# Weighted scatter of a graph kernel: two of eight edge tiles summed on TensorE instead of one

## The chip, the cores and the metric

The kernel runs on one core of a Trainium2 chip, as one program. The metric is the device time in microseconds of one execution; it was taken three times for the kernel before. Lower is better.

## What is computed

The reference chains four graph layers over 12,500 nodes with 32 features and 212,500 edges: an edge-wise tensor product, a weighted scatter sum followed by a 32x32 product, a mean over neighbours, and three spline convolutions. The change touches the second layer alone. It gathers a feature row for each edge, weighs it and adds it to another node's row:

```python
gathered = x[cols] * vals[:, None]
z = jax.ops.segment_sum(gathered, rows, num_segments=x.shape[0])
return z @ weight
```

Here `rows` is the edge list `src` (unsorted), `cols` is `dst` (sorted) and `vals` is `edge_weight`.

## The kernel before

The work of this layer is `stage_scatter` (line 1460). The edges are padded to 208 groups (`NG`) of 1024, each group being eight tiles (`J`) of 128 edges, one edge for each partition. A loop of 52 trips (`TRIPS`) unrolls four groups (`U`); it runs inside a loop of passes, of which this input needs one. There is one instruction stream for each engine, written by hand, and semaphores order them.

For each group m:

- SyncE (SP) loads the relative positions, eight windows of the feature table (`win`) and the line of source indices (`line`), some groups ahead.
- VectorE (DVE) makes the 0/1 matrix `placeT` (line 1680). TensorE (PE) multiplies it with the windows and so draws one feature row for each of the 1024 edges into PSUM: `drawn_ps`, 256 columns of the bank `sc_shared` (line 1734, "draw" below).
- DVE compares the indices of the *next* group with each other (`compare`, lines 1621 to 1644: `same`, `before`, `later`, `move`, `row`). The result is a row number for each edge, in which every node is named once for each tile.
- DVE weighs the drawn rows: `msg = drawn_ps * nrm_all` (line 1690).
- Seven tiles (`SENT`) are **sent**. PE adds up edges with the same node inside a tile by `same` x `msg` into `totals`, 32 columns for each tile of the same bank (line 1744, "totals" below). ScalarE (ACT) copies `totals` to `acc` (line 1599). GpSimd (POOL) adds the rows to tables in DRAM, one indirect DMA for each tile (line 1580), turning through four tables. A DMA to a table waits for the one before it on that table.
- One tile (`BANKED`) is **banked**. Node number n is split into an owner partition and a key, n = 100 x owner + key. DVE makes the 0/1 matrices `owner` [128, 128] and `hot` [128, 100] (lines 1684 and 1686) and the wide product `wide[e, key, c] = hot[e, key] * msg[e, c]`, 3200 columns (line 1694, "wide product" below). PE multiplies `owner` with `wide` and accumulates over all groups in the seven other PSUM banks, six of 512 columns and one of 128 (line 1712, "banked product" below). It does so one group later, between the draw and the totals.

What couples the engines: the draw of a group waits for `kept`, that is for ACT's copy of the totals of the group before, since both lie in one bank. `compare` waits for the totals of the group before (line 1630), and its last step for `flushed`, which POOL raises inside its sends (line 1643). So DVE and PE can run some two groups ahead of POOL, and no further.

At the end of the stage the last banked product follows, ACT and DVE copy the seven banks to `h`, POOL waits for its last DMAs, and a barrier opens the next stage. Every other stage is the same in both kernels.

Of the kernel before, what the change touches and what calls it, by code (L numbers as in the profile page):

```python
# [9 lines left out]
ALU = mybir.AluOpType  # L10
# [4 lines left out]
P = 128  # L15
J = 8
# [77 lines left out]
def bc(ap, shape, axis):  # L94
    return ap.unsqueeze(axis).broadcast_to(shape)
# [1364 lines left out]
def stage_scatter(nc, ctx, table, srcf_d, rel_d, sums_d, z, iota_c, idx_all, nrm_all, base_all, passes_all):  # L1460

    m_ = Maker(nc, ctx)
    BANKED = 1
    SENT = J - BANKED
    ROUND = 1.5 * 2 ** 23
    SENTS = SENT * C
# [14 lines left out]
    part = m_.sb("sc_part", [P, NG, BANKED])  # L1484
    key = m_.sb("sc_key", [P, NG, BANKED])
    hot = [[m_.sb(f"sc_hot{b}_{i}", [P, NB]) for i in range(BANKED)] for b in range(2)]
    owner = [[m_.sb(f"sc_owner{b}_{i}", [P, P]) for i in range(BANKED)] for b in range(2)]
    wide = [[m_.sb(f"sc_wide{b}_{i}", [P, NB, C]) for i in range(BANKED)] for b in range(2)]
    lower = m_.sb("sc_lower", [P, P])
    spare = m_.sb("sc_spare", [P, 1])  # L1490
# [10 lines left out]
    win_loaded = [m_.sem(f"sc_win_loaded{b}") for b in range(U)]  # L1501
    scattered = [m_.sem(f"sc_scattered{k}") for k in range(TABLES)]
    (shaped, setup, blank, started, based, placed, drawn, floated, compared, steps, rows_ready, weighed, picked, widened, widened2,
     totalled, kept, flushed, moved, asked, summed) = (m_.sem("sc_" + n) for n in (
        "shaped", "setup", "blank", "started", "based", "placed", "drawn", "floated", "compared", "steps", "rows_ready", "weighed",
        "picked", "widened", "widened2", "totalled", "kept", "flushed", "moved", "asked", "summed"))
    STEPS = 4
    rel_v = rel_d.rearrange("(g t e) -> g t e", t=J, e=P)
    line_v = srcf_d.rearrange("(g e) -> g e", e=GROUP)
# [8 lines left out]
    with nc.Block() as block:  # L1518
# [69 lines left out]
        @block.scalar  # L1588
        def _(act):
            act.sem_inc(kept, 1)  # L1590
            act.sem_inc(widened2, 1)
            passes = passes_of(act)
            with act.Fori(0, passes) as p:
                with act.Fori(0, TRIPS) as it:
                    for b in range(U):
                        m = act.snap((p * TRIPS + it) * U + b + 1)
                        act.wait_ge(totalled, m + 1)
                        act.wait_ge(flushed, m)
                        act.activation(acc[b][:, :, :].rearrange("p t c -> p (t c)"), totals, ACT.Copy).then_inc(kept, 1)  # L1599
                        for i in range(1, BANKED):  # L1600
                            act.wait_ge(picked, (m + 1) * (2 * BANKED))
                            act.wait_ge(summed, m)
                            for c in range(C):
                                ins = act.activation(wide[b % 2][i][:, :, c], hot[b % 2][i][:, :], ACT.Copy,
                                                     scale=msg[b % 2][:, SENT + i, c:c + 1])
                            ins.then_inc(widened2, 1)
            act.wait_ge(summed, passes * NG + 2)
            for i in range(BANKS // 2):
                act.activation(z[:, :, :].rearrange("p b c -> p (b c)")[:, 512 * i:512 * i + 512], bank[i][0:NP, :], ACT.Copy)

        @block.vector
        def _(dve):
# [35 lines left out]
            for b in range(2):  # L1648
                for i in range(BANKED):
                    chain.do(dve.memset(wide[b][i][:, :, :], 0.0))  # L1650
                    chain.do(dve.memset(owner[b][i][:, :], 0.0))
            dve.sem_inc(based, 1)  # L1652
            dve.sem_inc(widened, 1)
# [17 lines left out]
            with dve.Fori(0, passes) as p:  # L1671
                with dve.Fori(0, TRIPS) as it:
                    for b in range(U):
                        trip = dve.snap(p * TRIPS + it)
                        m = dve.snap(trip * U + b + 1)
                        group = dve.snap(it * U + b)
                        tile = bass.ds(group, 1)
                        s = b % 2
                        dve.wait_ge(rel_loaded[b], dve.snap(trip + 1) * 16)
                        dve.tensor_scalar(placeT[s][:, :], rel[b][:, :], node[:, 0:1], None, ALU.is_equal).then_inc(placed, 1)  # L1680
                        dve.wait_ge(summed, m)
                        dve.wait_ge(widened, m)
                        for i in range(BANKED):
                            dve.tensor_scalar(owner[s][i][:, :], iota_c[:, 0:P], part[:, tile, i], None, ALU.is_equal)\
                               .then_inc(picked, 1)
                            dve.tensor_scalar(hot[s][i][:, :], iota_c[:, 0:NB], key[:, tile, i], None, ALU.is_equal)\
                               .then_inc(picked, 1)
                        compare(group + 1, (b + 1) % U, uses(trip, b, 1), s, dve.snap(m + 1))
                        dve.wait_ge(drawn, m + U)
                        dve.tensor_tensor(msg[s][:, :, :], drawn_ps.rearrange("p (j c) -> p j c", c=C),  # L1690
                                          bc(nrm_all[:, bass.ds(group * J, J)], [P, J, C], 2), ALU.mult).then_inc(weighed, 1)
                        dve.wait_ge(weighed, m)
                        dve.wait_ge(picked, (m + 1) * (2 * BANKED))
                        dve.tensor_tensor(wide[s][0][:, :, :], bc(hot[s][0][:, :], [P, NB, C], 2),
                                          bc(msg[s][:, SENT, :], [P, NB, C], 1), ALU.mult).then_inc(widened, 1)
                dve.wait_ge(placed, (p + 1) * NG + U)
                dve.tensor_scalar(node[:, :], node[:, :], float(WT), None, ALU.add).then_inc(moved, 1)
                dve.tensor_scalar(base_sb[:, :], base_sb[:, :], float(WT), float(DUMP), ALU.add, ALU.min).then_inc(moved, 1)
                dve.wait_ge(moved, 2 * p + 4)
            dve.wait_ge(summed, passes * NG + 2)  # L1700
            for i in range(BANKS // 2, BANKS):
                width = min(512, ALL - 512 * i)
                dve.tensor_copy(z[:, :, :].rearrange("p b c -> p (b c)")[:, 512 * i:512 * i + width], bank[i][0:NP, 0:width])

        @block.tensor
        def _(pe):
            def banked(s, start=False, stop=False):

                for i in range(BANKED):
                    for n in range(BANKS):  # L1710
                        width = min(512, ALL - 512 * n)
                        ins = pe.matmul(bank[n][:, 0:width], owner[s][i][:, :],  # L1712
                                        wide[s][i][:, :, :].rearrange("p b c -> p (b c)")[:, 512 * n:512 * n + width],
                                        start=start, stop=stop and i == BANKED - 1)
                    if start:
                        break
                ins.then_inc(summed, 1)

            pe.sem_inc(drawn, U)
            pe.sem_inc(totalled, 1)  # L1720
            pe.wait_ge(blank, U)
            pe.wait_ge(based, 1)
            banked(1, True)
            passes = passes_of(pe)
            with pe.Fori(0, passes) as p:
                with pe.Fori(0, TRIPS) as it:
                    for b in range(U):
                        trip = pe.snap(p * TRIPS + it)
                        m = pe.snap(trip * U + b + 1)
                        s = b % 2  # L1730
                        pe.wait_ge(placed, m + U)
                        pe.wait_ge(win_loaded[b], pe.snap(trip + 1) * (16 * J))
                        pe.wait_ge(kept, m)
                        pe.matmul(drawn_ps, placeT[s][:, :], win[b][:, :, :].rearrange("p t c -> p (t c)"),
                                  start=True, stop=True).then_inc(drawn, 1)
                        pe.wait_ge(picked, m * (2 * BANKED))
                        pe.wait_ge(widened, m)
                        if BANKED > 1:
                            pe.wait_ge(widened2, m)
                        banked((b + 1) % 2)  # L1740
                        pe.wait_ge(compared, m + U)
                        pe.wait_ge(weighed, m)
                        for j in range(SENT):
                            ins = pe.matmul(totals[:, C * j:C * j + C], same[(b + 1) % 2][:, j, :],  # L1744
                                            msg[s][:, j, :], start=True, stop=True)
                        ins.then_inc(totalled, 1)
            pe.wait_ge(widened, passes * NG + 1)
            if BANKED > 1:
                pe.wait_ge(widened2, passes * NG + 1)
            banked(1, stop=True)  # L1750

def stage_scattered_product(nc, ctx, sums_d, weight, x, z, part, ident):
# [435 lines left out]
```

## Time and profile before

| | us |
|---|---|
| median of 3 runs | 14038.33 |
| lowest and highest | 14035.38 and 14039.08 |
| the profiled execution's own time | 14062.99 |
| its span in the profile | 14061.3 |

| engine | busy share of the span |
|---|---|
| PE | 73% |
| DVE | 53% |
| ACT | 58% |
| POOL | 72% |

These shares are over all stages. The scatter stage is the stretch from about 2737 to 5894 us, 22% of the span. In the trace a float32 matmul of the program appears as two MATMUL records with two LDWEIGHTS records, so seven matmuls read "x14".
### The profile page before, as it was taken

How to read it: one execution, taken by the hardware profiler on the slowest of the kernel's cores; microseconds unless marked ns; L12 is line 12 of the kernel's file. 1: busy time of each engine (PE TensorE's matmuls, PEld its weight loads, DVE VectorE, ACT ScalarE, POOL GpSimd, SP SyncE). 2: the span in 40 equal slices, each digit the busy share in tenths (PEclk: the TensorE clock that was granted, in tenths of full speed). 3: DMA queues.
4: the chain of work that ended last, by engine and by line, in shares of the span. 5: the costliest groups of instructions: out<-in, count | busy, mean ns of one | idle time of the engine just before them, and what ended most of it. 6: DMA issues, size and time to landing. Idle time of an engine off the chain costs nothing. (4 is left out here: it accounts for less than half of the span.)

```text
span 14061.3 us, 300000 instructions
## 1 busy us (share of the span) xinstructions
PE 10310.1 (73%) x77117; PEld 6168.4 (44%) x77117; DVE 7459.3 (53%) x21255; ACT 8115.5 (58%) x30517; POOL 10130.1 (72%) x9210
## 2 busy tenths in 40 slices
PE   1888888777777777599996666666666666666666
PEld 1444444444444444378884333334333333333333
DVE  4888888855555555455553333334333334333333
ACT  3444444300000000077776888886988886988887
POOL 1666666588888888677775777775777775777775
PEclk5999999877777777689998999998999998999998
DMA  3333333333333333300001111111111111111111
GB/s 113 69 69 69 69 69 69 62 44 43 44 43 43 44 43 44 46 12 13 12 12 21 21 21 21 21 21 21 21 21 21 21 21 21 21 21 21 21 21 21
DMA packets 1019719, 504.23 MB, mean 36 GB/s; under 512 B 692150, under 2 KB 958854, under 8 KB 1017860
## 3 DMA queue, kind: packets, MB, share of 16 engines
q0 software_dynamic: 456320, 150.71, 11.6%
q1 hardware_dynamic: 502370, 222.92, 6.7%
q10 hardware_dynamic: 60960, 129.78, 3.4%
q8 instruction: 31, 0.51, 0.0%
q14 instruction: 38, 0.31, 0.0%
HBM read 426.65 MB, written 75.99 MB: 36 GB/s over the span
## 5 line engine op out<-in xcount | busy, mean ns | idle before, releaser
L724 POOL DMA_INDIRECT got_s<-table,idx_s x4992 | 4771.5, 956 | 1604.1 <-issue 1465.5
L768 ACT ACTIVATE xk_s<-got_s,bas_s 128x32 f32<-128x32 f32 x19968 | 4421.0, 309 | 369.1 <-DMA got_s<-table,idx_s 355.6
L880 PE MATMUL cross_s<-spot_s,xk_s 128*128 128x256 f32 x9984 | 3457.1, 439 | 1526.3 <-ACT xk_s L768 1280.3
L880 PEld LDWEIGHTS cross_s<-spot_s,xk_s 128*128 128x128 f32 x9984 | 1634.1, 202 | 3272.0 <-issue 1721.4
L1580 POOL DMA_INDIRECT sums_d<-sc_acc,sc_row x1456 | 2682.5, 1842 | 464.7 <-issue 462.3
L783 DVE TENSOR_TENSOR agg<-agg,out_s 128x16 f32 x5040 | 828.9, 164 | 3772.0 <-PE out_s L838 3765.9
L1027 POOL DMA_INDIRECT p_got<-table,p_idx x1672 | 1599.8, 957 | 805.6 <-issue 479.6
L817 DVE TENSOR_TENSOR spot_s<-bas_s,place_s 128x256 f32<-128x256 f32 x4992 | 2082.9, 419 | 2.3
L1599 ACT ACTIVATE sc_acc<-sc_shared 128x224 f32<-128x224 f32 x208 | 74.4, 358 | 3047.8 <-PE sc_shared L1744 3047.8
L736 ACT ACTIVATE kept_s<-cross_s 128x512 f32<-128x512 f32 x2496 | 1456.1, 583 | 277.2 <-PE cross_s L880 276.5
L1712 PE MATMUL sc_bank<-sc_wide,sc_owner 128*128 128x512 f32 (+1 forms) x2940 | 1529.2, 683 | 35.6 <-DVEq L1652 34.2
L1172 DVE TENSOR_TENSOR p_prod<-p_ys,p_hid 128x1024 f32<-128x1024 f32 x1248 | 1469.4, 1219 | 55.9 <-PE p_ys L1329 4.2
L465 POOL DMA_INDIRECT n_got<-table,n_idx x1040 | 1057.0, 1016 | 322.1 <-issue 315.0
L838 PE MATMUL out_s<-kept_s,wt_s 128*32 128x128 f32 x20160 | 813.7, 311 | 497.9 <-ACT kept_s L736 494.3
L1712 PEld LDWEIGHTS sc_bank<-sc_wide,sc_owner 128*128 128x128 f32 x2940 | 723.7, 246 | 906.7 <-issue 868.2
L494 ACT ACTIVATE n_kept<-n_crossing 125x400 bf16<-125x400 f32 x2496 | 1038.8, 563 | 57.5 <-PE n_crossing L629 23.5
L1744 PE MATMUL sc_shared<-sc_msg,sc_same 128*128 128x32 f32 x2912 | 554.6, 357 | 588.2 <-DVE sc_msg L1690 588.2
L838 PEld LDWEIGHTS out_s<-kept_s,wt_s 128*32 128x32 f32 x20160 | 611.0, 123 | 767.9 <-issue 763.2
L629 PE MATMUL n_crossing<-n_hot,n_owner 128*128 128x400 f16 x2496 | 902.2, 361 | 53.0 <-DVE n_hot L574 51.2
L603 PE MATMUL n_out<-n_kept,n_terms 125*96 125x96 bf16 x10500 | 939.1, 217 | 0.0
L603 PEld LDWEIGHTS n_out<-n_kept,n_terms 125*96 125x96 bf16 x10500 | 863.1, 134 | 147.2
L1329 PE MATMUL p_ys<-p_stk,p_wy 32*128 32x256 f32 x9984 | 716.8, 401 | 269.9 <-DVE p_prod L1172 218.9
(295 smaller groups left out, 11145.2 us busy)
## 6 DMA issues: line engine op xcount, KB each, us to landing
p_hid<-hid_d ACTq DMA_DIRECT2D x209, 512.0 KB
sc_line<-srcf_d SPq DMA_DIRECT2D x209, 448.0 KB
got_s<-table,idx_s POOLq DMA_INDIRECT x4992
bas_s<-basis_d SPq DMA_DIRECT2D x624, 80.0 KB
p_win<-table SPq DMA_DIRECT2D x1680, 2.0 KB
p_got<-table,p_idx POOLq DMA_INDIRECT x1672
sc_win<-table SPq DMA_DIRECT2D x1664, 2.0 KB
sums_d<-sc_acc,sc_row POOLq DMA_INDIRECT x1456
```

What stands on the lines that cost most here:

```text
L465: pool.indirect_dma_start(out=got[b][:, j, 0:C], out_offset=None, in_=table[:, :], in_offset=bass.IndirectOffsetOnAxis(ap=idx[b][:, j:j + ...
L603: ins = pe.matmul(out[b][0:TERMS, 0:SLOTS * WT], terms[:, a, :], kept[b][:, a, :], start=(a == 0), stop=(a == NB - 1))
L724: pool.indirect_dma_start(out=got[b][:, j, :], out_offset=None, in_=table[:, :], in_offset=bass.IndirectOffsetOnAxis(ap=idx[b][:, j:j + 1] ...
L736: act.activation(kept[s][:, :, 2 * r * WT:2 * (r + 1) * WT], cross[r][:, :, :, :].rearrange("p k t n -> p k (t n)"), ACT.Copy).then_inc(mo ...
L768: ins = act.activation(xk[s][:, j, k, :], got[b][:, j, :], ACT.Copy, scale=bas[b][:, j, k:k + 1])
L817: dve.tensor_tensor(spot[s][:, j, :, :], bc(bas[b][:, j, 4:20], [P, K12, WT], 2), bc(place[s][:, j, :], [P, K12, WT], 1), ALU.mult).then_i ...
L838: ins = pe.matmul(out[s][C * q:C * q + C, 0:J * WT], wt[:, 4 * i + q, :], kept[s][:, 4 * i + q, :], start=(i == 0), stop=(i == K12 // 4 - 1))
L880: ins = pe.matmul(cross[j // 2][:, :, j % 2, :], xk[s][:, j, :, :].rearrange("p k c -> p (k c)"), spot[s][:, j, :, :].rearrange("p k n -> ...
L1027: pool.indirect_dma_start(out=got[b][:, j, 0, :], out_offset=None, in_=table[:, :], in_offset=bass.IndirectOffsetOnAxis(ap=idx[b][:, j:j + ...
L1172: dve.tensor_tensor(prod[(b + r) % 2][:, 2 * k:2 * k + 2, :].rearrange("p q (s n) -> p q s n", s=2), ys[:, 2 * k:2 * k + 2, :].rearrange(" ...
L1580: pool.indirect_dma_start(out=sums_d[k][:, :], out_offset=bass.IndirectOffsetOnAxis(ap=row[b][:, j:j + 1], axis=0), in_=acc[b][:, j, :], i ...
L1712: ins = pe.matmul(bank[n][:, 0:width], owner[s][i][:, :], wide[s][i][:, :, :].rearrange("p b c -> p (b c)")[:, 512 * n:512 * n + width], s ...
```

## The change

`BANKED` goes from 1 to 2, and `SENT` from 7 to 6. POOL issues six indirect DMAs for a group instead of seven, and PE does two banked products instead of one. With two banked tiles:

- the wide product of tile 0 stays on DVE but reads the drawn rows from PSUM. The weight moves into `hot` as a second operation of that instruction. PE's totals now wait for this product too (`widened, m + 1`), because both touch the bank `sc_shared`;
- the wide product of tile 1 is made by ACT: 32 copies of `hot` [128, 100], one for each channel, scaled by that channel of `msg`, each writing every 32nd element of `wide`;
- PE adds tile 0's product one group later as before, and tile 1's **two** groups later, with a semaphore of its own (`summed2`), and `owner` has four buffers instead of two;
- two more tiles `wide` and six more `owner` are cleared at the start, and two banked products more stand at the end.

```diff
-    BANKED = 1
+    BANKED = 2
...
-    owner = [[m_.sb(f"sc_owner{b}_{i}", [P, P]) for i in range(BANKED)] for b in range(2)]
+    owner = [[m_.sb(f"sc_owner{b}_{i}", [P, P]) for i in range(BANKED)] for b in range(U)]
...
         def _(act):
             act.sem_inc(kept, 1)
-            act.sem_inc(widened2, 1)
+            act.sem_inc(widened2, 2)
...
                         for i in range(1, BANKED):
                             act.wait_ge(picked, (m + 1) * (2 * BANKED))
-                            act.wait_ge(summed, m)
+                            act.wait_ge(summed2, m + 2)
                             for c in range(C):
                                 ins = act.activation(wide[b % 2][i][:, :, c], hot[b % 2][i][:, :], ACT.Copy,
                                                      scale=msg[b % 2][:, SENT + i, c:c + 1])
                             ins.then_inc(widened2, 1)
...
                         dve.wait_ge(summed, m)
                         dve.wait_ge(widened, m)
+                        if BANKED > 1:
+                            dve.wait_ge(summed2, m)
+                            dve.wait_ge(widened2, m)
                         for i in range(BANKED):
-                            dve.tensor_scalar(owner[s][i][:, :], iota_c[:, 0:P], part[:, tile, i], None, ALU.is_equal)\
+                            dve.tensor_scalar(owner[b][i][:, :], iota_c[:, 0:P], part[:, tile, i], None, ALU.is_equal)\
                                .then_inc(picked, 1)
-                            dve.tensor_scalar(hot[s][i][:, :], iota_c[:, 0:NB], key[:, tile, i], None, ALU.is_equal)\
-                               .then_inc(picked, 1)
+                            if i == 0:
+                                dve.tensor_scalar(hot[s][i][:, :], iota_c[:, 0:NB], key[:, tile, i],
+                                                  nrm_all[:, bass.ds(group * J + SENT, 1)], ALU.is_equal, ALU.mult)\
+                                   .then_inc(picked, 1)
...
-                        dve.wait_ge(weighed, m)
                         dve.wait_ge(picked, (m + 1) * (2 * BANKED))
                         dve.tensor_tensor(wide[s][0][:, :, :], bc(hot[s][0][:, :], [P, NB, C], 2),
-                                          bc(msg[s][:, SENT, :], [P, NB, C], 1), ALU.mult).then_inc(widened, 1)
+                                          bc(drawn_ps[:, C * SENT:C * SENT + C], [P, NB, C], 1), ALU.mult).then_inc(widened, 1)
...
                         pe.wait_ge(picked, m * (2 * BANKED))
                         pe.wait_ge(widened, m)
+                        banked(0, (b - 1) % U, (b + 1) % 2)
                         if BANKED > 1:
                             pe.wait_ge(widened2, m)
-                        banked((b + 1) % 2)
+                            banked(1, (b - 2) % U, b % 2)
                         pe.wait_ge(compared, m + U)
                         pe.wait_ge(weighed, m)
+                        pe.wait_ge(widened, m + 1)
...
-            pe.wait_ge(widened, passes * NG + 1)
+            banked(0, U - 1, 1, stop=BANKED == 1)
             if BANKED > 1:
-                pe.wait_ge(widened2, passes * NG + 1)
-            banked(1, stop=True)
+                pe.wait_ge(widened2, passes * NG + 2)
+                banked(1, U - 2, 0)
+                banked(1, U - 1, 1, stop=True)
```

PE's order in the loop of the stage, one group. Before:

```order
L1734 MATMUL sc_shared<-sc_win,sc_placeT 128x256
L1736 REGISTER_ALU
L1712 MATMUL sc_bank<-sc_wide_0,sc_owner_0 128x512 x6
L1712 MATMUL sc_bank<-sc_wide_0,sc_owner_0 128x128
L1744 MATMUL sc_shared<-sc_msg,sc_same 128x32 x7
```

and with the change:

```order
L1746 MATMUL sc_shared<-sc_win,sc_placeT 128x256
L1748 REGISTER_ALU
L1725 MATMUL sc_bank<-sc_wide_0,sc_owner_0 128x512 x6
L1725 MATMUL sc_bank<-sc_wide_0,sc_owner_0 128x128
L1725 MATMUL sc_bank<-sc_wide_1,sc_owner_1 128x512 x6
L1725 MATMUL sc_bank<-sc_wide_1,sc_owner_1 128x128
L1756 REGISTER_ALU
L1758 MATMUL sc_shared<-sc_msg,sc_same 128x32 x6
```

A second banked product has come between the draw and the totals, and the totals have one matmul less.

ACT's order in the same loop, two groups. Before:

```order
L1599 ACTIVATE sc_acc<-sc_shared 128x224
L1597 REGISTER_ALU
L1599 ACTIVATE sc_acc<-sc_shared 128x224
L1597 REGISTER_ALU
L1599 ACTIVATE sc_acc<-sc_shared 128x224
```

and with the change:

```order
L1600 ACTIVATE sc_acc<-sc_shared 128x192
L1602 REGISTER_ALU
L1603 REGISTER_ALU
L1605 ACTIVATE sc_wide_1<-sc_hot_1,sc_msg 128x100 x32
L1600 ACTIVATE sc_acc<-sc_shared 128x192
```

The 32 copies of a group stand ahead of the next copy of the totals, for which PE's draw waits.

## Rows read from the trace of the kernel before

**Rows 1.** Groups of the page: busy, mean ns, then idle before and releaser.

```profile
L1580 POOL DMA_INDIRECT sums_d<-sc_acc,sc_row x1456 | 2682.5, 1842 | 464.7 <-issue 462.3
```

**Rows 2.** Busy time by engine in the loop: PE, PEld, DVE, ACT, POOL, PEclk, DMA.

```profile
2760.00:5860.00 3100.00, 2275.79 (x6234) 1353.29 (x6234) 1755.27 (x2487) 74.40 (x208) 2658.37 (x1441) 0.73 0.35 44
```

**Rows 3.** Waits, 3500 to 5500 us: total us, times, longest.

```profile
DVE sc_row L1644 <- POOLq L1579: 826.9, 133, 7.2
```

**Rows 4.** Timeline of all engines, 4000 to 4032 us.

```profile
4002.68 0.42 DVE L1690 TENSOR_TENSOR sc_msg<-sc_shared,nrm_all 128x256 f32<-128x256 f32 x1
4002.85 1.55 POOL L1580 DMA_INDIRECT sums_d<-sc_acc,sc_row  x1 [0.30 <-issue]
...
4018.13 3.49 DVE L1694 TENSOR_TENSOR sc_wide<-sc_hot,sc_msg 128x3200 f32<-128x3200 f32 x1
...
4019.89 3.16 POOL L1580 DMA_INDIRECT sums_d<-sc_acc,sc_row  x1 [0.30 <-issue]
...
4022.68 1.09 DVE L1631 TENSOR_TENSOR sc_same<-sc_line,sc_srcf 128x896 f32<-128x896 f32 x1
...
4023.35 1.85 POOL L1580 DMA_INDIRECT sums_d<-sc_acc,sc_row  x1 [0.30 <-issue]
```

**Rows 5.** Timeline of PE in the first groups, 2753 to 2830 us.

```profile
2772.25 7.23 PE L1712 MATMUL sc_bank<-sc_wide,sc_owner 128*128 128x512 f32 x14
...
2781.41 0.70 PE L1734 MATMUL sc_shared<-sc_win,sc_placeT 128*128 128x256 f32 x2 [0.45 <-ACT sc_acc L1599]
2781.95 5.53 PE L1712 MATMUL sc_bank<-sc_wide,sc_owner 128*128 128x512 f32 x14
2787.32 1.65 PE L1744 MATMUL sc_shared<-sc_msg,sc_same 128*128 128x32 f32 x14
2789.41 0.70 PE L1734 MATMUL sc_shared<-sc_win,sc_placeT 128*128 128x256 f32 x2 [0.45 <-ACT sc_acc L1599]
```

**Rows 6.** Timeline of DVE in the first groups, 2700 to 2775 us.

```profile
2742.18 2.73 DVE L1650 MEMSET sc_wide<- 128x3200 f32 x1 [0.73 <-DVE sc_owner L1651]
...
2763.67 1.09 DVE L1631 TENSOR_TENSOR sc_same<-sc_line,sc_srcf 128x896 f32<-128x896 f32 x1
...
2771.31 0.28 DVE L1680 TENSOR_SCALAR sc_placeT<-sc_rel,sc_node 128x128 f32<-128x128 f32 x1
```

**Rows 7.** ScalarE: groups of the page and by form, and its timeline at 8009 us.

```profile
L768 ACT ACTIVATE xk_s<-got_s,bas_s 128x32 f32<-128x32 f32 x19968 | 4421.0, 309 | 369.1 <-DMA got_s<-table,idx_s 355.6
...
L297 ACT ACTIVATE ba_hat<-ba_hab,ba_knot 128x384 f32<-128x384 f32 x52 | 50.1, 963 | 1.7
...
L294 ACT ACTIVATE ba_hab<-ba_clip,ba_knot 128x384 f32<-128x384 f32 x52 | 32.0, 615 | 28.8 <-DVE ba_clip L329 27.6
...
8009.47 3.50 ACT L768 ACTIVATE xk_s<-got_s,bas_s 128x32 f32<-128x32 f32 x16 [0.67 <-DMA got_s<-table,idx_s]
```

**Rows 8.** Busy time and PEclk of single stretches; columns as in Rows 2.

```profile
2772.70:2776.10 3.40, 3.40 (x6) 1.34 (x5) 3.30 (x6) 0.00 (x0) 2.79 (x3) 0.50 0.46 58
2776.10:2800.00 23.90, 18.49 (x70) 10.56 (x68) 16.78 (x24) 0.71 (x2) 21.12 (x10) 1.00 0.45 89
...
4001.00:4005.00 4.00, 1.76 (x15) 1.64 (x14) 2.35 (x3) 0.00 (x0) 3.39 (x3) 0.98 0.27 8
4005.00:4011.70 6.70, 4.64 (x7) 2.40 (x8) 6.14 (x10) 0.36 (x1) 6.09 (x3) 0.50 0.25 19
```

**Rows 9.** Timeline of the loop's first copy of totals, and of the stage's end.

```profile
2761.69 0.36 ACT L1599 ACTIVATE sc_acc<-sc_shared 128x224 f32<-128x224 f32 x1 [30.92 <-PE sc_shared L1744]
...
5852.59 0.36 ACT L1599 ACTIVATE sc_acc<-sc_shared 128x224 f32<-128x224 f32 x1 [13.66 <-PE sc_shared L1744]
...
5853.92 7.81 PE L1712 MATMUL sc_bank<-sc_wide,sc_owner 128*128 128x512 f32 x14 [1.37 <-DVE sc_wide L1694]
...
5861.77 2.08 DVE L1703 COPY h<-sc_bank 125x512 f32<-125x512 f32 x4 [6.92 <-PE sc_bank L1712]
...
5894.30 0.20 POOL L1767 MEMSET sp_diag<- 128x128 f32 x1 [5.61 <-POOLq L2118]
```

More of the change, by code:

```diff
@@ L1503, in stage_scatter @@
     (shaped, setup, blank, started, based, placed, drawn, floated, compared, steps, rows_ready, weighed, picked, widened, widened2,
-     totalled, kept, flushed, moved, asked, summed) = (m_.sem("sc_" + n) for n in (
+     totalled, kept, flushed, moved, asked, summed, summed2) = (m_.sem("sc_" + n) for n in (
         "shaped", "setup", "blank", "started", "based", "placed", "drawn", "floated", "compared", "steps", "rows_ready", "weighed",
-        "picked", "widened", "widened2", "totalled", "kept", "flushed", "moved", "asked", "summed"))
+        "picked", "widened", "widened2", "totalled", "kept", "flushed", "moved", "asked", "summed", "summed2"))
     STEPS = 4
@@ L1607, in _ @@
             act.wait_ge(summed, passes * NG + 2)
+            if BANKED > 1:
+                act.wait_ge(summed2, passes * NG + 4)
             for i in range(BANKS // 2):
@@ L1650, in _ @@
                     chain.do(dve.memset(wide[b][i][:, :, :], 0.0))
+            for b in range(U):
+                for i in range(BANKED):
                     chain.do(dve.memset(owner[b][i][:, :], 0.0))
@@ L1682, in _ @@
                         dve.wait_ge(widened, m)
+                        if BANKED > 1:
+                            dve.wait_ge(summed2, m)
+                            dve.wait_ge(widened2, m)
                         for i in range(BANKED):
-                            dve.tensor_scalar(owner[s][i][:, :], iota_c[:, 0:P], part[:, tile, i], None, ALU.is_equal)\
+                            dve.tensor_scalar(owner[b][i][:, :], iota_c[:, 0:P], part[:, tile, i], None, ALU.is_equal)\
                                .then_inc(picked, 1)
-                            dve.tensor_scalar(hot[s][i][:, :], iota_c[:, 0:NB], key[:, tile, i], None, ALU.is_equal)\
-                               .then_inc(picked, 1)
+                            if i == 0:
+                                dve.tensor_scalar(hot[s][i][:, :], iota_c[:, 0:NB], key[:, tile, i],
+                                                  nrm_all[:, bass.ds(group * J + SENT, 1)], ALU.is_equal, ALU.mult)\
+                                   .then_inc(picked, 1)
+                            else:
+                                dve.tensor_scalar(hot[s][i][:, :], iota_c[:, 0:NB], key[:, tile, i], None, ALU.is_equal)\
+                                   .then_inc(picked, 1)
                         compare(group + 1, (b + 1) % U, uses(trip, b, 1), s, dve.snap(m + 1))
@@ L1700, in _ @@
             dve.wait_ge(summed, passes * NG + 2)
+            if BANKED > 1:
+                dve.wait_ge(summed2, passes * NG + 4)
             for i in range(BANKS // 2, BANKS):
@@ L1706, in _, with banked @@
         def _(pe):
[L1707 to L1717, printed above, removed]
+            def banked(i, slot, s, start=False, stop=False):
+                for n in range(BANKS):
+                    width = min(512, ALL - 512 * n)
+                    ins = pe.matmul(bank[n][:, 0:width], owner[slot][i][:, :],
+                                    wide[s][i][:, :, :].rearrange("p b c -> p (b c)")[:, 512 * n:512 * n + width],
+                                    start=start, stop=stop)
+                ins.then_inc(summed2 if i else summed, 1)
             pe.sem_inc(drawn, U)
@@ L1722, in _ @@
             pe.wait_ge(based, 1)
-            banked(1, True)
+            banked(0, 3, 1, start=True)
+            pe.sem_inc(summed2, 2)
             passes = passes_of(pe)
```

## The prediction

> **What bounds the kernel now.** I read the page first. Its costliest groups put the scatter stage's indirect DMAs at 1842 ns each on POOL, 1456 of them, with 465 us idle before them [rows 1]. The busy time by engine comes next: in the loop POOL is busy for 2658 of 3100 us, PE for 2276, DVE for 1755, ACT for 74, at a PEclk of 0.73 [rows 2]. The waits say who holds whom: DVE stands 827 us in 133 groups, 6.2 us in each, before the last step of `compare`, until POOL raises `flushed` [rows 3]. PE and ACT wait for DVE and PE in turn. So POOL sets the pace and the others stand behind it. One group takes (5852.59 - 2761.69) / 207 = **14.93 us** from one copy of the totals to the next [rows 9].
>
> The timeline shows what these 14.93 us are. A plain send takes 1.55 us and 0.30 us of issue, 1.85 together; seven are 12.95. One send in each group is long: it starts at 4019.89, while the wide product runs from 4018.13 to 4021.62, and ends at 4023.05, 3.16 long [rows 4]. The send after it takes 1.85 and lies across the compare at 4022.68. Ends are 1.43 us after the DVE instruction's end in both. 12.95 + 1.61 + 0.30 = 14.86, nearly the whole period. Both DVE instructions read two tensors from SBUF. The weighing at 4002.68 reads PSUM and SBUF; the send at 4002.85 starts inside it and takes its plain 1.55 [rows 4].
>
> **The change, part by part.**
>
> *POOL.* Six sends are 6 x 1.85 = 11.1 us. The wide product now reads PSUM, like the weighing, so I take its 1.61 us away too. The compares stay: 0.3 to about 1 us. POOL then needs 11.4 to 12.1 us. If the wide product still held it, 1.61 more, 13.0 to 13.7.
>
> *PE.* In the first groups POOL was not yet full and the loop shows PE's own pace. From the draw at 2781.41 to the next at 2789.41 it is **8.00 us**, with one wait of 0.45 for ACT's copy. The banked product is 2787.32 - 2781.95 = 5.37 of it, at PEclk 1.00 [rows 5, 8]. The change adds one banked product, 5.37, and takes one of seven totals, whose 14 records last 1.65: two of them, 0.22. PE's loop is 8.00 + 5.37 - 0.22 = **13.15 us**. PE must do this between one `kept` and the next; nothing hides it, and I expect it to become the bound.
>
> *The clock.* The same banked product lasts 7.23 us where 3.4 us of it fall into a stretch at 0.50, against 5.53 at 1.00 [rows 5, 8]: a fall costs 1.7 us. The clock fell at 4005.0, after a stretch of 4.0 us in which PE was busy for 1.76 us, and with the narrow totals alone for nearly all of that [rows 8]. It held at 1.00 for the 23.9 us from 2776.1, across two sequences of totals, a 0.45 us wait and a draw. The changed loop has the same sequence with one total less, between banked products twice as long, and no other gap. So I take 1.00 throughout.
>
> *DVE.* From `same` at 2763.67 to the next `placeT` at 2771.31 it needs 7.64 us [rows 6], and this begins when the totals of the group before are done. The compares shrink by a seventh, some 0.4. So the wide product ends some 7.3 us after the totals. PE's next totals come 0.45 + 0.5 + 10.7 = 11.7 us after: the new wait on `widened` is passed 4 us before it is reached. Behind the wait stand the totals and ACT's copy. One `owner` and one `hot` more are under 1 us, in the slack. The added waits on `summed2` and `widened2` name work of two groups back.
>
> *ACT.* A copy of 32 elements with a scale from a tensor lasts 0.309 us; 16 of them take 3.50, so they start (3.50 - 0.309) / 15 = 0.213 apart, with 0.096 of overlap [rows 7]. From 32 to 384 elements, 0.309 to 0.615, an element costs 0.87 ns, so 100 contiguous elements last 0.368. But `wide` is written at every 32nd element. The one strided write of the trace, at every 12th element, takes 0.963 where the contiguous one takes 0.615 [rows 7]: 0.91 ns for each element, 0.09 us for 100. That gives 0.459 long and, with the overlap, 0.363 apart. 32 copies are 11.6 us; with the copy of the totals, 0.36, ACT needs **12.0 us** of the 13.15. The bounds: contiguous cost, 32 x 0.272 + 0.36 = 9.1; no overlap, 32 x 0.459 + 0.36 = 15.05. I take the middle, since the row with the same operands shows the overlap. ACT's next copy of totals stands behind the 32, and PE's draw behind that: past 13.1 us ACT is the bound.
>
> The Trainium skill, "ScalarE: Activation LUTs", section "Rules for kernel authors", sends multiplications to VectorE and budgets about 0.3 us and 0.83 ns an element for each ACTIVATE. By it alone the 32 copies take 32 x 0.383 = 12.3 us as an estimate, ACT 12.6, and the sum below would be the same. "SBUF — State Buffer", "Door 1: The DMA port swizzle", says that each access to a new 16-byte line pays a penalty; by this every 32nd element costs what every 12th does, and the trace's strided row agrees that there is one.
>
> *SP.* One seventh fewer source indices are loaded; it runs ahead and is not waited for.
>
> *Start and end.* Two `wide` memsets of 2.73 and six small ones, which with the 0.73 gap after them are 0.9 each, add 11 us, and the doubled `part` and `key` half a microsecond [rows 6]. The first group gets its second banked product, 5.4 - 0.2. Together **+16.7**. At the end 5894.30 - 5852.55 = 41.75 us go from the last totals to the next stage, mostly POOL's backlog [rows 9]. Now POOL has none, and PE ends last: it waits for the last 32 copies, 12.0, does two banked products, 10.7 and some 2.3 for a clock that has fallen in the wait (7.81 against 5.53), then 2.08 of copies and 5.6 to the barrier's end [rows 9]. That is 32.7: **-9.1**.
>
> **Sum.** 207 x (13.15 - 14.93) = -368.9; +16.7; -9.1: **-361 us**. The profiled execution's own 14062.99 becomes 13702. It lay 24.7 above the median, and I carry the difference over: 14038.3 - 361 = **13677 us**.
>
> **The rivals.**
>
> *The clock falls in some groups.* Each fall gives back 1.7 us. One in every group makes the loop 14.85 and the total 14029; one in every other group 14.0 and **13853**. For it: in the steady loop of before the clock fell in about every group, and totals, wait and draw are all thin work. Against it: the first groups, with the same sequence and more of it, kept 1.00. The Trainium skill, "TensorE: Matmul & The Clock Gate", section "A second HAM failure mode: psum-queue depth-cycling", tells of short idles between groups of matmuls that made the clock oscillate in a kernel. By that rule this rival would be the forecast; the 23.9 us at 1.00 speak against it.
>
> *ACT is the bound, and still below the old pace.* At 0.42 us from copy to copy the loop is 32 x 0.42 + 0.41 = 13.85, the total **13821**. For it: no row has this stride. The margin is only 1.1 us in a group, 0.034 in a copy.
>
> *ACT is the bound and the kernel becomes slower.* The point is (14.90 - 0.41) / 32 = 0.453 us from copy to copy; the strided penalty of 0.91 ns doubled gives just this (0.549 - 0.096), no overlap gives 0.459. At 0.459 the loop is 15.1 and the total **14081**; at three times the penalty, 0.544, the loop is 17.8 and the total 14640. For it: the stride is 128 bytes against 48, while PE and DVE use `wide` too. Against: the measured penalty is already paid by an access that reaches no neighbour.
>
> *The send still waits behind the wide product.* With 1.61 POOL needs 13.0 to 13.7; if a send met the product's start each time, 3.4 on top of the 11.1, the loop is 14.5 and the total **13957**. The send at 4002.85 speaks against it.
>
> **How the numbers follow.** PE-bound at full clock, the forecast: 0.52. Clock falls: 0.20. ACT-bound, faster: 0.12. ACT-bound, slower: 0.12. POOL held: 0.04. 0.2% of this kernel, 28 us, is about what can be told from no change. Faster by more than that: 0.52 + 0.19 of the clock case + 0.10 + 0.03 = 0.84. Slower by more: 0.11. The rest, 0.05, is within. The forecast's own range is 13640 to 13745: a loop of 13.0 to 13.45. The whole range goes from 13640 up to 13950, which takes in most of the clock and ACT cases and leaves out the slower one and the ends of the others, about 0.19.
>
> **What would show it.** In the changed profile: draws 13.15 us apart; PEclk over 0.95 in the loop; PE idle only some 0.45 us before each draw, put down to ACT's copy; POOL idle 1 us or more in each group, no send of 3.2 us, and DVE no longer waiting for POOL but for the totals; the 32 copies near 0.46 us each and 11.6 from first to last. It would be wrong if PE waited longer than 0.5 us for ACT, if PEclk were at 0.8, or if POOL had no idle time.

## The result and the profile after

| | before | after |
|---|---|---|
| median of four runs, us | 14036.85 (14035.22 to 14039.08) | 13696.55 (13689.74 to 13698.91) |
| profiled execution, its own time | 14062.99 | 13698.05 |
| its span | 14061.3 | 13695.9 |

The ratio of the medians is 0.9757, with a 95% interval from 0.9741 to 0.9772: 340 us faster. The forecast was 13677, in a range from 13640 to 13950. The profiled executions differ by 365.4 us in span, since the one of before was slower than its kernel's other runs: by 24.7 us against the median of three that the prediction had, by 26.1 against the median of four above.

The groups of the page stand against [rows 1]. POOL makes six sends in place of seven, and the two other costly groups of the loop are new in kind or size:

```profile
L1581 POOL DMA_INDIRECT sums_d<-sc_acc,sc_row x1248 | 2075.0, 1663 | 701.4 <-issue 359.3
L1725 PE MATMUL sc_bank<-sc_wide,sc_owner 128*128 128x512 f32 (+1 forms) x5880 | 2296.1, 548 | 46.2 <-DVEq L1657 42.6
...
L1605 ACT ACTIVATE sc_wide<-sc_hot,sc_msg 128x100 f32<-128x100 f32 x6656 | 1827.2, 456 | 0.0
```

A send has come down from 1842 to 1663 ns, and only half of the idle time before the sends is issue; the rest is waiting. The busy time by engine in the loop stands against [rows 2] (PE, PEld, DVE, ACT, POOL, PEclk, DMA share, GB/s):

```profile
2800.00:5300.00 2500.00, 2403.98 (x7957) 1289.01 (x7958) 1589.61 (x2655) 1710.42 (x6265) 1890.77 (x1138) 1.00 0.33 44
```

PE is busy for 96% of the time, with PEclk at 1.00 where it was 0.73. The waits stand against [rows 3] (3500 to 5300 us, some 136 groups; total us, times, longest):

```profile
ACT sc_acc L1600 <- PE sc_shared L1758: 568.2, 136, 4.2
DVE sc_same L1634 <- PE sc_shared L1758: 387.5, 136, 3.0
DVE sc_owner L1692 <- ACT sc_wide L1605: 250.6, 136, 1.9
POOL sums_d L1581 <- ACT sc_acc L1600: 223.1, 134, 1.7
...
PE sc_shared L1746 <- ACT sc_acc L1600: 69.1, 136, 0.6
```

The wait that set the pace before, DVE for POOL, is gone. ACT and DVE wait for PE's totals, POOL for ACT's copy of them, and PE waits only 0.5 us in a group. The timeline of PE alone is this chain, to be read beside [rows 5]:

```profile
4000.32 0.67 PE L1746 MATMUL sc_shared<-sc_win,sc_placeT 128*128 128x256 f32 x2 [0.51 <-ACT sc_acc L1600]
...
4000.82 10.91 PE L1725 MATMUL sc_bank<-sc_wide,sc_owner 128*128 128x512 f32 x28
...
4011.57 1.42 PE L1758 MATMUL sc_shared<-sc_msg,sc_same 128*128 128x32 f32 x12
```

The next draw is at 4013.50. From draw to banked products 0.50, through both of them 10.75, from the totals to the next draw 1.93: 13.18 us. The same group on the other engines, beside [rows 4, 7]:

```profile
4000.07 8.79 ACT L1605 ACTIVATE sc_wide<-sc_hot,sc_msg 128x100 f32<-128x100 f32 x32
...
4000.95 0.95 DVE L1638 TENSOR_TENSOR sc_before<-sc_same,sc_lower 128x768 f32<-128x768 f32 x1
4001.05 2.29 POOL L1581 DMA_INDIRECT sums_d<-sc_acc,sc_row  x1 [1.71 <-ACT sc_acc L1600]
...
4003.56 3.48 DVE L1706 TENSOR_TENSOR sc_wide<-sc_hot,sc_shared 128x3200 f32<-128x3200 f32 x1
4003.65 1.56 POOL L1581 DMA_INDIRECT sums_d<-sc_acc,sc_row  x1 [0.30 <-issue]
...
4009.12 0.29 DVE L1692 TENSOR_SCALAR sc_owner<-iota_c,sc_part 128x128 f32<-128x128 f32 x1 [1.88 <-ACT sc_wide L1605]
```

The send at 4003.65 starts inside the wide product, which now reads PSUM, and takes its plain time. The only long one is at 4001.05: it starts inside `before`, a product of two SBUF tensors, and ends 1.44 us after it, as its like did in [rows 4].

The loop's first and last copy of totals and the stage's end, beside [rows 9]:

```profile
2773.18 0.33 ACT L1600 ACTIVATE sc_acc<-sc_shared 128x192 f32<-128x192 f32 x1 [44.66 <-PE sc_shared L1758]
...
5503.49 0.33 ACT L1600 ACTIVATE sc_acc<-sc_shared 128x192 f32<-128x192 f32 x1 [4.17 <-PE sc_shared L1758]
...
5512.55 13.65 PE L1725 MATMUL sc_bank<-sc_wide,sc_owner 128*128 128x512 f32 x28 [3.64 <-ACT sc_wide L1605]
...
5526.24 2.08 DVE L1717 COPY h<-sc_bank 125x512 f32<-125x512 f32 x4 [27.75 <-PE sc_bank L1725]
...
5529.67 0.20 POOL L1782 MEMSET sp_diag<- 128x128 f32 x1 [14.14 <-POOLq L2133]
```

**Where the time went.** The loop is (5503.49 - 2773.18) / 207 = 13.190 us a group, against 14.932: -360.6. The first copy of totals comes 11.5 later: 13.8 more inside the stage, and 2.3 less ahead of it, since the stage's first DVE instruction starts at 2734.27, not 2736.58. From the last copy to the next stage it is 26.2 us, against 41.7: -15.5. The sum, -364.6, is the difference of the spans but for 0.8.

### The profile page after: what moved, and what is told of

Its sections match the earlier page's. It is cut to its first block and busy times, and to the rows that moved or that the text cites. A ratio compares the mean times of both kernels' runs of the same rounds, so it can differ in the third digit from the quotient of the medians.

```text
span 13695.9 us, 312547 instructions
## 1 busy us (share of the span) xinstructions
PE 10672.5 (78%) x79641; PEld 6218.9 (45%) x79641; DVE 7445.4 (54%) x21679; ACT 9914.0 (72%) x37173; POOL 9523.5 (70%) x9002
## 5 line engine op out<-in xcount | busy, mean ns | idle before, releaser
L1581 POOL DMA_INDIRECT sums_d<-sc_acc,sc_row x1248 | 2075.0, 1663 | 701.4 <-issue 359.3
L1725 PE MATMUL sc_bank<-sc_wide,sc_owner 128*128 128x512 f32 (+1 forms) x5880 | 2296.1, 548 | 46.2 <-DVEq L1657 42.6
L1605 ACT ACTIVATE sc_wide<-sc_hot,sc_msg 128x100 f32<-128x100 f32 x6656 | 1827.2, 456 | 0.0
L1725 PEld LDWEIGHTS sc_bank<-sc_wide,sc_owner 128*128 128x128 f32 x5880 | 1086.2, 190 | 1265.9 <-issue 1251.3
L1339 PE MATMUL p_sums<-p_prod,p_adder 128*32 128x512 f32 x5008 | 668.8, 606 | 95.6 <-DMA p_wy<-wy_laid_d 95.6
```

Source lines behind the costliest of these rows:

```text
L1581: pool.indirect_dma_start(out=sums_d[k][:, :], out_offset=bass.IndirectOffsetOnAxis(ap=row[b][:, j:j + 1], axis=0), in_=acc[b][:, j, :], i ...
L1725: ins = pe.matmul(bank[n][:, 0:width], owner[slot][i][:, :], wide[s][i][:, :, :].rearrange("p b c -> p (b c)")[:, 512 * n:512 * n + width] ...
```

## The experiments

Each kernel was compared with runs of the kernel before on the same chip; there were three chips. Those runs had medians of 14052.48 us (the first four kernels), 14059.99 (the next four) and one run of 14060.83 (the last). Loops are from copy to copy of the totals.

### The kernel before once more

`before_again` is the kernel before, unchanged. Expected:

> The kernel before, unchanged, for a second profile. The profiled execution of before lay 24.7 us above the median of its unprofiled runs. If that was one slower execution, this one lies within 10 us of the median 14037 and the loop's period is about 14.81 us; if the trace costs the POOL-bound loop 24.7 us each time, it lies near 14062 again, with 14.93 us in a group.

Its profiled execution took 14050.49 us, with a loop of 14.912, where seven runs beside it have a median of 14052.48. So this profiled execution was not slower than its neighbours, and profiling alone does not account for the 24.7 us of the first one. The loop of 14.81 us, which was expected if those 24.7 us had all lain in the first one's loop, did not come either.

### The wide product from PSUM alone

`psum_only`, edit against the kernel after:

```diff
-    BANKED = 2
+    BANKED = 1
```

> One banked tile and seven sends as before; only the wide product reads PSUM with the weight in hot, and the totals wait for it. Theory A (POOL was held by a VectorE product with two SBUF inputs, and any way of taking that away gives most of the gain): seven sends of 1.855 and 0.3 to 0.7 for the compares, a loop of 13.3 to 13.7 us, 13700 to 13785 us in all, no send of 3.2 us. Theory B (the gain comes from the send that moved to PE; the collision has little part in it): a loop near 14.9 us and about 14035.

Measured: 13742.38 us (four runs), ratio 0.978 (0.9764 to 0.9796), a loop of 13.41 us. The waits, and the busy time:

```profile
DVE sc_row L1647 <- POOLq L1580: 427.1, 133, 6.3
PE sc_shared L1758 <- DVE sc_wide L1706: 371.9, 105, 6.9
```

```profile
2800.00:5300.00 2500.00, 1887.01 (x5577) 1119.65 (x5576) 1556.09 (x2228) 66.48 (x186) 2104.25 (x1300) 0.77 0.38 49
```

POOL still sets the pace: 2104.25 us of sends in 186.5 groups are 11.28 each, and seven issues of 0.30 make 13.38. The long send is gone from the wide product, and this alone, without ACT's copies and without a second banked product, brings 310 us: 1.5 us a group (14.91 to 13.41). That the collision with the product costs this much is shown.

### Two banked tiles, the product from SBUF

`sbuf_two_banked`:

```diff
-  bc(drawn_ps[:, C * SENT:C * SENT + C], [P, NB, C], 1), ALU.mult)
+  bc(msg[s][:, SENT, :], [P, NB, C], 1), ALU.mult)
```

with the weight taken out of `hot` again and the wait on `weighed` put back before the product.

> Two banked tiles and six sends, but the wide product reads msg in SBUF again. Theory A: the long send comes back; in the phase that the changed kernel has, it would start with the product and last 4.8 us, POOL would need up to 15 us; POOL then sets the pace again and falls into the phase of the kernel before, 11.1 + 1.6 + 0.3 to 0.7 = 13.0 to 13.4, which is PE's 13.19 or a little over: 13697 to 13760. Theory B: exactly as the changed kernel, 13697, no long sends.

Measured: 13695.44 us, ratio 0.9744 (0.9728 to 0.9761), a loop of 13.190, to the last digit that of the kernel after. Yet the long sends are back, as the timeline and the group of the sends from 2800 to 5400 us show:

```profile
4006.65 3.49 DVE L1702 TENSOR_TENSOR sc_wide<-sc_hot,sc_msg 128x3200 f32<-128x3200 f32 x1
```

```profile
4008.38 3.19 POOL L1581 DMA_INDIRECT sums_d<-sc_acc,sc_row  x1 [0.30 <-issue]
```

```profile
L1581 POOL DMA_INDIRECT sums_d<-sc_acc,sc_row x1182 | 2239.4, 1895 | 360.9 <-issue 360.6 <-DMA sums_d<-sc_acc,sc_row 0.3
```

The same row of the kernel after is

```profile
L1581 POOL DMA_INDIRECT sums_d<-sc_acc,sc_row x1183 | 1967.5, 1663 | 634.8 <-ACT sc_acc L1600 325.8 <-issue 307.5 <-DMA sums_d<-sc_acc,sc_row 1.5
```

With the product in SBUF POOL has no idle time but issue, yet no engine waits for it, and PE sets the pace. Its 13.19 us are not a fixed need: a held send ends 1.43 us after the product's end, so the earlier it starts inside, the longer it is, and two sends of a group are held here, the other by `before`:

```profile
4004.29 1.91 POOL L1581 DMA_INDIRECT sums_d<-sc_acc,sc_row  x1 [0.30 <-issue]
```

In `order_and_sbuf` below the same six sends take less. So of the change's two parts either alone brings most of the gain (310 and 357 us), and both together bring no more than the second. They do not add up, because PE's 13.19 bounds both together.

### The totals ahead of the second banked product

If PE is the bound, its 0.5 us wait for ACT's copy is worth removing. `totals_before_bank1` puts the totals between the two banked products, so that the copy runs beside the second:

```diff
-            pe.sem_inc(summed2, 2)
+            pe.sem_inc(summed2, 1)
...
-                        if BANKED > 1:
-                            pe.wait_ge(widened2, m)
-                            banked(1, (b - 2) % U, b % 2)
...
                         ins.then_inc(totalled, 1)
+                        if BANKED > 1:
+                            pe.wait_ge(widened2, m + 1)
+                            banked(1, (b - 1) % U, (b + 1) % 2)
```

> As the changed kernel, but PE multiplies tile 1's banked product after the totals instead of before them, and one group later instead of two. Theory: PE is the bound, and its only gap is the 0.5 us in which it waits for ScalarE's copy of the totals; the product now covers this gap: loop 13.19 - 0.5 = 12.7 us, one product less at the end, 13580 to 13600 us. Rival: something else sets 13.19 too (POOL with 11.8, VectorE's chain), then less than half of it comes, over 13645.

A miss: 14615.41 us, ratio 1.0402 (1.0384 to 1.0419), a loop of 17.67. The waits and PE's timeline:

```profile
DVE sc_owner L1692 <- PE sc_bank L1725: 935.7, 102, 10.6
...
PE sc_shared L1755 <- DVE sc_wide L1706: 296.2, 102, 3.2
```

```profile
4008.88 1.64 PE L1755 MATMUL sc_shared<-sc_msg,sc_same 128*128 128x32 f32 x12 [2.76 <-DVE sc_wide L1706]
4010.33 7.22 PE L1725 MATMUL sc_bank<-sc_wide,sc_owner 128*128 128x512 f32 x14
```

ACT's wait for `summed2` before its copies, and the two waits at the end, are lowered by 2 as well, so the counter's new start changes DVE's wait alone. With `summed2` starting at 1, DVE's wait before `owner` asks for the banked product that PE is just doing; DVE stands 9.2 us a group there, its wide product comes late, and PE waits 2.8 us for it. The clock falls behind that gap: the next banked product takes 7.22 us, not 5.5. The next run tells whether it was the counter or the order. `owner` has four buffers, so the wait may ask for less. `totals_before_bank1_owner_free` is the same order with the waits of the kernel after and

```diff
-            pe.sem_inc(summed2, 2)
+            pe.sem_inc(summed2, 3)
```

> As totals_before_bank1, but VectorE's wait before owner asks for the banked product of three groups back (owner has four buffers) instead of the last one. If that wait was what made the loop 17.7 us, the loop is 12.7 us, PE's one gap of 0.5 us is gone and PEclk stays at 1.00: about 100 us below the changed kernel, ratio 0.968 to 0.970. If the new order itself is at fault (totals reached before the wide product is done), PE still stands some us before the totals and the loop stays over 13.2.

Measured: **13549.58 us**, ratio 0.964 (0.9624 to 0.9656), a loop of 12.53: faster than both kernels, by 510 us against the one before. Busy time and PE's timeline:

```profile
2800.00:5300.00 2500.00, 2500.00 (x8392) 1343.72 (x8390) 1656.91 (x2794) 1799.79 (x6589) 1991.90 (x1200) 1.00 0.35 46
```

```profile
4003.69 0.60 PE L1746 MATMUL sc_shared<-sc_win,sc_placeT 128*128 128x256 f32 x2
4004.13 5.54 PE L1725 MATMUL sc_bank<-sc_wide,sc_owner 128*128 128x512 f32 x14
4009.50 1.42 PE L1755 MATMUL sc_shared<-sc_msg,sc_same 128*128 128x32 f32 x12
4010.76 5.62 PE L1725 MATMUL sc_bank<-sc_wide,sc_owner 128*128 128x512 f32 x14
4016.21 0.60 PE L1746 MATMUL sc_shared<-sc_win,sc_placeT 128*128 128x256 f32 x2
```

PE has no gap left, so it was the counter and not the order. 0.66 us a group are gained, more than the 0.5 expected: the wait of 0.51, and 0.15 since what follows the totals now starts 1.26 us after their start, where they took 1.42 in full. This shows PE to be the bound of the kernel after.

### The better order with the product in SBUF

`order_and_sbuf` joins the two edits above.

> The last one with the wide product from SBUF. In the changed kernel the source made no difference (0.9744 against 0.9757), since POOL with its long send needed just under 13.19. Theory: with PE at 12.7 that cover is gone, POOL sets the pace with 6 x 1.855 + 1.6 + 0.3 to 0.7 = 13.0 to 13.4, ratio 0.973 to 0.978. Rival: the source never matters with six sends, then the ratio is that of totals_before_bank1_owner_free.

Measured: 13635.37 us, ratio 0.9701 (0.9685 to 0.9717), a loop of 12.87. DVE waits for POOL again:

```profile
DVE sc_row L1647 <- POOLq L1580: 520.2, 139, 3.9
```

The same stretch of time on DVE and POOL:

```profile
4001.47 3.49 DVE L1702 TENSOR_TENSOR sc_wide<-sc_hot,sc_msg 128x3200 f32<-128x3200 f32 x1
...
4003.07 3.32 POOL L1581 DMA_INDIRECT sums_d<-sc_acc,sc_row  x1 [0.30 <-issue]
```

Here the source of the product is worth 86 us that it was not worth beside PE's slower order. POOL sets the pace, as expected, but at 12.87 us, under the 13.0 to 13.4 (and the ratio of 0.973 to 0.978) that were given: only the wide product holds a send in this phase (207 sends, against 7 held by `before`), while in `sbuf_two_banked` `before` held 206 more.

### Most of the second banked product left out

`bank1_left_out`: PE does one of the seven matmuls of tile 1's banked product, so that this tile's sums are missing from six banks.

```diff
-                for n in range(BANKS):
+                for n in (range(BANKS) if i == 0 or stop else range(BANKS - 1, BANKS)):
```

> The changed kernel; PE leaves out six of the seven matmuls of tile 1's banked product in each group, so that tile's sums are missing from six banks. Theory (PE is the bound and its second banked product is on the path in full): the loop falls to POOL's own pace, 6 x 1.855 + 0.7 = 11.8 to 12.0 us, about 13430 to 13450. Rival (ScalarE's copies, or VectorE's wait for them, would set it anyway): a loop over 12.5.

Measured: 13350.82 us (one run), a loop of 11.49, under the 11.8 to 12.0 expected, and so 80 to 100 us under the time expected. DVE waits for POOL:

```profile
DVE sc_row L1647 <- POOLq L1580: 326.0, 143, 2.9
```

So POOL comes next behind PE, at 11.5 us with six sends and the product in PSUM. The expectation took POOL's load from the kernel after (11.77); how often a send meets a compare varies with the order of things, which was not tested further.

### The copies written side by side, and in halves

`copies_contiguous` writes ACT's copies of tile 1 one behind the other in `wide`, in a layout that the banked product does not expect:

```diff
-  act.activation(wide[b % 2][i][:, :, c], hot[b % 2][i][:, :], ACT.Copy,
+  act.activation(wide[b % 2][i][:, :, :].rearrange("p b c -> p (b c)")[:, NB * c:NB * c + NB], hot[b % 2][i][:, :], ACT.Copy,
```

> The changed kernel, but ScalarE writes its 32 copies side by side instead of every 32nd element; tile 1's channels then lie in the wrong places and its sums are wrong. My sum had a copy at 0.459 us with the stride and 0.368 without, and starts 0.096 earlier than the end of the one before. In the changed kernel copies last 0.456 but start 0.27 apart. If the stride only lengthens the tail of a copy, they last 0.37 here and start 0.27 apart again, 8.7 for 32; if the stride costs pace, 32 take under 8.0. The loop stays 13.19 in both cases.

Measured: 13693.16 us (one run), a loop of 13.190. The group of the copies, and one group's 32:

```profile
L1605 ACT ACTIVATE sc_wide<-sc_hot,sc_msg 128x100 f32<-128x100 f32 x6070 | 1649.3, 367 | 0.0
```

```profile
4001.51 8.70 ACT L1605 ACTIVATE sc_wide<-sc_hot,sc_msg 128x100 f32<-128x100 f32 x32
```

A contiguous copy is 0.09 us shorter, as predicted from the strided row of [rows 7]; but 32 of them take 8.70 us against 8.79. They start (8.70 - 0.367) / 31 = 0.269 us apart, and the strided ones (8.79 - 0.456) / 31 = 0.269 too. The stride lengthens each copy, and the next one starts no later for it.

`copies_in_halves` makes 64 copies of 50 elements, which loads ACT until it should be the bound:

```diff
-                                ins = act.activation(wide[b % 2][i][:, :, c], hot[b % 2][i][:, :], ACT.Copy,
-                                                     scale=msg[b % 2][:, SENT + i, c:c + 1])
+                                for half in (slice(0, 50), slice(50, 100)):
+                                    ins = act.activation(wide[b % 2][i][:, half, c], hot[b % 2][i][:, half], ACT.Copy,
+                                                         scale=msg[b % 2][:, SENT + i, c:c + 1])
```

> The changed kernel with ScalarE's 32 copies of 100 elements cut into 64 of 50; the result is the same. Starts of copies with a scale lie 0.213 apart at 32 elements and 0.27 at 100, so about 0.23 at 50: 64 x 0.23 = 14.6 and 0.4 around them, ScalarE needs 15.0 to 15.2 us in a group and becomes the bound. Theory (the rival 'ScalarE is the bound' is real and starts at 13.1 us): loop 15.0 to 15.2, PE waits 2 us in each group before the draw for ScalarE's copy of the totals, and the total is 14060 to 14110, no gain over the kernel before. If PE's gap makes the clock fall, PE's own loop grows by 1.7 to 14.9 and stays hidden; PEclk would then show under 0.9. Rival (ScalarE's copies are not on the path, since tile 1 is summed two groups later): the loop stays 13.19.

Measured: 14052.21 us beside 14060.83 (one run each), a loop of 14.88. Busy time, waits, timeline:

```profile
2800.00:5300.00 2500.00, 2250.00 (x7056) 1187.89 (x7055) 1382.30 (x2352) 2483.20 (x10918) 1604.12 (x1009) 0.95 0.30 39
```

```profile
PE sc_shared L1747 <- ACT sc_acc L1600: 180.0, 121, 2.1
```

```profile
4009.49 14.67 ACT L1606 ACTIVATE sc_wide<-sc_hot,sc_msg 128x50 f32<-128x50 f32 x64
4009.66 0.70 PE L1747 MATMUL sc_shared<-sc_win,sc_placeT 128*128 128x256 f32 x2 [1.97 <-ACT sc_acc L1600]
...
4010.20 12.61 PE L1726 MATMUL sc_bank<-sc_wide,sc_owner 128*128 128x512 f32 x28
```

ACT is busy for 99% and sets the pace; its 14.67 us and the copy of the totals, 0.33, less their overlap, are the loop of 14.88. That is a little under the 15.0 to 15.2 expected. But for 9 us the gain is gone. The rival that made ACT the bound was a real mechanism; the copies as they are need 9.0 us, 4.2 less than PE. Behind the 1.97 us gap the banked products take 12.61 us, not 10.91: the clock fell there, at the 1.7 us that the prediction priced. It fell 74 times in the 207 groups, so PEclk is 0.95, not the under 0.9 that the expectation named.

## Why the prediction was right

**POOL.** The collision was right and so was its remedy: six sends with their issues take 1890.77 / 189.5 + 1.80 = 11.8 us, predicted 11.4 to 12.1. The fourth rival, the wide product still holding the sends, is out for a product from PSUM; beside PE, in `sbuf_two_banked`, POOL spent 13.2, inside the 13.0 to 13.7 given; where it sets the pace itself, in `order_and_sbuf`, 12.87. What the prediction did not see is that then too PE would have been as late, so that the change of source was worth nothing here.

**PE.** 13.15 predicted, 13.19 measured. The banked products are right (10.75 against 10.74); from the totals to the next draw it is 1.93, not 1.87, because the wait for ACT's copy is 0.51 and not 0.45. This is a hair over the 0.5 that the prediction named as a sign of being wrong, but ACT's 32 copies are not the cause: ACT stands idle for 4.17 us between them and that copy. That PE is the bound is shown from both sides: less work for it gives 11.49, a better order of the same work 12.53.

**The clock.** 1.00 through the loop, as predicted. The rival of falls in some groups had a chance of 0.20 and did not occur. In this kernel PE paused 0.5 us in each group for 2700 us at 1.00. Longer pauses brought it: with up to 2.1 us (`copies_in_halves`) the clock fell to its lower level 74 times in 207 groups, with some 2.8 us (`totals_before_bank1`) 206 times. The Trainium skill, "TensorE: Matmul & The Clock Gate", section "A second HAM failure mode: psum-queue depth-cycling", tells of falls with short idles between groups of matmuls. Pauses of half a microsecond brought none here; the falls behind those of about 2 and 2.8 us agree with it.

**DVE.** The wide product ends at 4007.04, 7.2 us after the totals, predicted 7.3. The prediction passed over the added waits, since they name work of two groups back. They are not quite idle: DVE stands 1.84 us a group before `owner` until ACT has made the 32 copies, since those begin only when that group's totals are done. It stays in DVE's slack, which is 2.8 us after that.

**ACT.** This term was mis-sized: 12.0 us predicted, 9.02 measured (1710.42 / 189.5), just under the lower bound of 9.1. The step that failed is the overlap. The prediction took a copy's length, 0.459 (measured 0.456), and subtracted the overlap of short contiguous copies, 0.096. Strided ones overlap by 0.187. What carries over is not the overlap but the pace: 0.213 us from start to start at 32 elements and 0.269 at 100, strided or not, are 0.82 ns an element. By that 50 elements make 0.228, and `copies_in_halves` has (14.67 - 0.373) / 63 = 0.227. The prediction's own contiguous bound, 0.272 apart, had it right. It cost nothing in time, since ACT stayed under PE, but the chance of 0.24 for ACT as the bound was too high. The Trainium skill's budget ("ScalarE: Activation LUTs", "Rules for kernel authors") makes 12.3 us of the 32 copies as an estimate, if they are taken end to end; 8.79 were measured. The Trainium skill's penalty for a new 16-byte line ("SBUF — State Buffer", "Door 1: The DMA port swizzle") is seen in the length of a copy alone.

**Start and end.** +16.7 was predicted, +11.5 came: the memsets of `owner` were priced at 0.9 us each with a gap behind, but run in a row without one (2.5 us less), and 2.3 us had already been gained ahead of the stage, where the change touches nothing:

```profile
2749.35 1.97 DVE L1656 MEMSET sc_owner<- 128x128 f32 x8
```

At the end -9.1 was predicted, -15.5 came. The last copies take 9.1 us where 12.0 were taken, and 1.35 us lie between DVE's copies and the next stage, not 5.6; those 5.6 stood behind POOL's last send in [rows 9]'s stretch, and the prediction itself said that POOL's backlog would be gone.

**The sum.** Loop -368.9 against -360.6, start 5 too much, end 6 too little: -361 against -364.6 in the profile. That the sum is so near is in part luck, for the errors of the parts nearly cancel. The loop's 8.3 are the 0.04 us by which PE's period was set too short. The 19.5 us by which 13677 missed come from the last step, 14038.3 - 361, which carried down the 24.7 us between that execution and its median. The profiled execution's own 14063 - 361 = 13702 would have missed by 5.5. Where those 24.7 us lay in that execution stays open. The span of `before_again`, whose neighbours have a median of 14052 us, is 12.6 shorter, with 4.1 of them in the loop and 7.4 outside the stage; and outside the stage the trace of the kernel after, whose execution was near its median, is only 3.1 shorter.

## What to carry to other kernels

When an engine is relieved, work out the next engine's period from a stretch where it was not yet held up, as from the first groups here, and ask of each part of a change what it brings under that new bound: two remedies for one bottleneck do not add up. Of a stream of like instructions take the distance from start to start, not length less an overlap measured on another shape. And when a counter lets a producer run ahead, look at whom its first value makes wait: 1 or 3 here decided between 4% slower and 3.6% faster.

## What was not expected of the hardware

- ScalarE copies of 100 elements with a scale from a tensor start 0.269 us apart, whether they write contiguously (0.367 us each) or every 128 bytes (0.456 us each).
- A POOL send that starts inside a DVE product of two SBUF tensors ends about 1.43 us after that product's end: all 207 such sends with the wide product (3.19 us and more, `sbuf_two_banked`) and 204 with `before` (2.11 to 2.30 us, after). One that was already running when the product started was not held (207 of 207 at 1.54 to 1.57 us, the kernel before), nor were the 147 that started in the first 0.03 us of `same` in `order_and_sbuf`. So a product costs POOL more or less by the phase in which the two meet. The wide product with one input in PSUM held none: 312 of 312 sends that started inside it took 1.55 to 1.57 us.
- TensorE kept its upper clock level through 207 groups with a pause of 0.51 us in each 13.19, and lost it for a stretch behind pauses like that of 1.97 us (in about one group of three) and of 2.76 us (in nearly every one).
